# Experts' weights: eight large loads ahead of the second batch's loads, twenty-five small ones spread between its chunk loads

**Profiler page.** One profiled execution on the slowest core, in us unless ns is written; L12 is line 12 of the kernel. 1 busy time (PEld: TensorE's weight loads), 2 busy tenths in 40 slices (PEclk: granted clock), 3 DMA queues, 4 the chain that ended last, 5 costly groups with the idle time before them and its releaser, 6 DMA issues.

```text
span 1442.8 us, 58400 instructions
## 1 busy us (share of the span) xinstructions
PE 1368.4 (95%) x23408; PEld 1189.5 (82%) x23408; DVE 998.1 (69%) x2236; ACT 874.6 (61%) x920; POOL 323.4 (22%) x424
## 2 busy tenths in 40 slices
PE   4979999999999999999999999999999999997587
PEld 3868888888888888888888888888888888885586
DVE  7467677677677777777677677777777677676455
ACT  1546666666666666666666666666666666664354
POOL 3285111111111111111112111111111111111245
PEclk9999999999999999999999999999999999998698
DMA  5531222222222221222222222221222222210231
GB/s 161 168 111 33 76 77 66 76 76 63 76 76 66 76 60 52 73 76 66 76 76 65 75 76 67 75 71 44 72 75 73 69 76 71 68 40 5 62 95 62
DMA packets 72237, 105.54 MB, mean 73 GB/s; under 512 B 6966, under 2 KB 52513, under 8 KB 72194
## 3 DMA queue, kind: packets, MB, share of 16 engines
q1 hardware_dynamic: 66914, 97.52, 22.4%
q0 software_dynamic: 3584, 6.62, 1.4%
q10 hardware_dynamic: 1696, 0.80, 0.3%
HBM read 64.23 MB, written 41.60 MB: 73 GB/s over the span
## 4 chain that ended last, share of the span: by engine, by line
PE 90%; POOL 2%; SPq 2%; DVE 2%; issue 1%; DMA 1%; ACT 1%; POOLq 0%; DVEq 0%; ACTq 0%
PE ps L1200 44%; PE ps L1270 23%; PE ps L1289 19%; PE ps L1315 2%; POOL w_gu L546 1%; SPq L445 1%; POOL w_gu L544 1%; PE ps L1304 1%; PE ps L1399 1%; DMA mask_i<-mask_t 1%; PE ps L1416 1%; DVE hst_p L663 0%; SPq L410 0%; PE ps L1298 0%; SPq L399 0%
## 5 line engine op out<-in xcount | busy, mean ns | idle before, releaser
L1104 ACT ACTIVATE ex<-ps,m_bias,m_scale 120x1600 f32<-120x1600 f32 (+1 forms) x384 | 648.3, 1688 | 442.1 <-PE ps L1270 442.1
L744 DVE TENSOR_SCALAR ex<-ex 120x1600 f32<-120x1600 f32 (+1 forms) x384 | 389.4, 1014 | 163.9 <-ACT ex L1104 163.7
L1270 PE MATMUL ps<-qbd,kt 32*120 32x200 f32 (+1 forms) x6144 | 366.6, 353 | 7.8 <-POOL qbd L508 6.3
L1200 PE MATMUL ps<-wv_p,at_p 128*120 128x256 f32 (+1 forms) x2304 | 321.9, 290 | 0.0
L1200 PEld LDWEIGHTS ps<-wv_p,at_p 128*120 128x120 f32 (+1 forms) x2304 | 283.7, 182 | 33.6 <-ACT kt L1092 31.2
L1270 PEld LDWEIGHTS ps<-qbd,kt 32*120 32x120 f32 (+1 forms) x6144 | 245.6, 178 | 78.9 <-ACT ex L1104 30.9
L1200 PE MATMUL ps<-at_p,wk_p 128*128 128x362 f32 x1536 | 305.9, 342 | 0.6 <-DVE at_p L717 0.6
L1289 PE MATMUL ps<-ex,v_sb 120*17 120x100 f32 x12288 | 289.9, 250 | 3.8 <-DVE ex L744 3.8
L1289 PEld LDWEIGHTS ps<-ex,v_sb 120*17 120x17 f32 x12288 | 258.8, 98 | 36.2 <-issue 30.9
L1200 PEld LDWEIGHTS ps<-at_p,wk_p 128*128 128x128 f32 x1536 | 250.9, 190 | 32.5 <-issue 31.6
L579 POOL DMA_INDIRECT rec_d<-rec,slot_u x32 | 35.2, 1099 | 873.7 <-DVE slot_u L875 808.7
(11 more groups left out here) (151 smaller groups left out, 923.3 us busy)
## 6 DMA issues: line engine op xcount, KB each, us to landing
at_raw<-ctx_t SPq DMA_DIRECT2D x128, 361.0 KB, 3.0
rec_d<-zeros SPq DMA_DIRECT2D x32, 1040.0 KB, 5.7
recs<-rec_d SPq DMA_DIRECT2D x32, 130.0 KB, 2.1
x_all<-x SPq DMA_DIRECT2D x5, 640.0 KB, 11.8
x_in<-x SPq DMA_DIRECT2D x32, 100.0 KB
w_gu<-w_ffn SPq DMA_DIRECT2D x8, 352.0 KB, 5.4
rec_d<-rec,slot_u POOLq DMA_INDIRECT x32, 2.8
out<-y_out,dest POOLq DMA_INDIRECT x32, 2.5
```

Of the source, the lines that this page charges most:

```text
L744: dve.tensor_scalar(e, e, EXP_LO, EXP_HI, ALU.max, ALU.min).then_inc(clipped, 1)
L1104: ac.activation(ex[0:n, u % NE], sps[0:n], ACT.Exp, bias=column(m_bias, n, t, g), scale=column(m_scale, n, t, g)).then_inc(exped, 1)
L1200: last = pe.matmul(dst, lhs(a, k), rhs(b, k), start=q == 0, stop=q == len(todo) - 1)
L1270: last = pe.matmul(sps[0:n, i, m * HR * S:(m + 1) * HR * S], kt[rows, c % 2, m, o:o + n], qbd[rows, m].rearrange("p h s -> p (h s)"), star ...
```

**Starting point.**

| what | value |
|---|---|
| time, median of 3 runs | 1446.38 us (1444.45 to 1447.02) |
| profiled execution, its own time | 1444.57 us |
| its span in the trace | 1442.8 us |
| PE busy | 1368.4 us, 95% |
| DVE, ACT, POOL busy | 69%, 61%, 22% |
| mean granted TensorE clock | 0.978 |
| SP issues the 33 weight loads, 8 large ones first | 57.16 to 75.08 us |
| large weight load, median from issue to landing | 5.4 us |
| DVE ends the split of the third chunk | 66.92 us |
| SP issues the first chunk load of batch 1 | 75.60 us |
| POOL splits the first eight pieces | 76.64 to 103.48 us |
| last scores of batch 0 end | 96.23 us |
| PE ends the work of batch 0 that needs no new queries | 98.43 us |
| POOL splits the other eight pieces | 105.92 to 126.23 us |

**Reference program.**

```
# x (32,100,256), ctx (32,1444,256), 16 heads of 16, 8 experts of width 176
h = layernorm(x)
q, k, v = h@Wq.T+bq, ctx@Wk.T+bk, ctx@Wv.T+bv          # split in 16 heads
s = clip(q@k.T / 4, -50, 50); s = where(mask, s, -50)
p = softmax(s); p = p / (p.sum(-1) + 1e-8)
d = layernorm_gb(clip(rs,0,0.3) * ((p@v)@Wo.T + bo))
x = x + tanh(g_xattn) * d
z = layernorm(x); logits = z@router.T                    # top 2, softmax
out_e = (silu(z@gate_w[e].T) * (z@up_w[e].T)) @ down_w[e].T   # e = first choice
x = x + tanh(g_ffn) * weight_first * out_e
```

**Modification.** The loads of the eight large pieces stay where they were, ahead of everything that batch 1 loads. The 25 small loads move into batch 1's loop of chunk loads: behind chunk load c go the small ones number c, c+4, c+8 and so on, which makes seven, six, six and six. The one semaphore on which GpSimd waited for all 33 loads becomes two: the first eight pieces wait for the eight large loads, the other eight for the 25 small ones.

```
-        NWLOAD = sum(len(sources(k)) for k in range(SPLITS))
+        NDOWN = sum(len(sources(k)) for k in range(NGU, SPLITS))
...
-            for k in range(SPLITS):
-                for lo, hi, at, n, src in sources(k):
-                    sp.dma_start(piece(k)[1][lo:hi, at:at + n].bitcast(F32), src).then_inc(w_loaded, 16)
+            def load_part(k, part):
+                lo, hi, at, n, src = part
+                sp.dma_start(piece(k)[1][lo:hi, at:at + n].bitcast(F32), src
+                             ).then_inc(down_loaded if k >= NGU else up_loaded, 16)
+            for k in range(NGU):
+                load_part(k, sources(k)[0])
+            later = [(k, part) for k in range(NGU, SPLITS) for part in sources(k)]
...
                     load_chunk(b, c)
+                    if isinstance(b, int) and b == 1:
+                        for k, part in later[c::CPB]:
+                            load_part(k, part)
...
             def split_weights(some):
-                pool.wait_ge(w_loaded, 16 * NWLOAD)
+                if NGU in some:
+                    pool.wait_ge(down_loaded, 16 * NDOWN)
+                else:
+                    pool.wait_ge(up_loaded, 16 * NGU)
```

More of the change, by code:

```diff
@@ L261, in build @@
         wo_loaded = sem("wo_loaded")
-        w_loaded = sem("w_loaded")
+        up_loaded = sem("up_loaded")
+        down_loaded = sem("down_loaded")
         w_cleared = sem("w_cleared")
```

**Effect.** Faster: a run takes 0.51% less time than it did.

The kernel takes 1438.43 us (median of five runs, 1437.44 to 1440.10), against 1446.38 us (1444.26 to 1447.02) before. The ratio is 0.9949 with a 95% interval of 0.9937 to 0.9960, so it is faster by 0.5%. The profiled executions took 1438.43 and 1444.57 us, with spans of 1436.6 and 1442.8 us: the two traces have 6.2 us between them to account for, not the 7.95 us between the medians, because the profiled execution of before took 1.8 us less than the median of its runs. By the interval of the ratio the gain is 5.8 to 9.1 us.

The account below looks back on a forecast made before the run. The prediction took PE to bound the kernel and summed 6.3 + 2.7 + 1.5 - 0.7 - 0.8 = 9.0 us gained, all on PE's path. It expected 1437.4 us, with a range of 1433.5 to 1441.5.

Parts of the forecast that it names:

- the 1.5 us counted for the earlier chunk load: Third stretch of batch 0: chunk load issued near 67.5 instead of 75.6 us, stretch falls to about 10.0 us, 1.5 gained.
- The splitting starts near 66.7 us: GpSimd, waiting for the eight large loads alone, starts splitting near 66.7 instead of 76.64 us and ends near 94 to 95.
- The queries are built before PE ends batch 0: Border of batches 0 and 1: GpSimd has batch 1's queries ready before PE finishes batch 0, removing PE's 6.32 us wait.
- the 6.3 us: PE's wait at the border of batches 0 and 1 for queries GpSimd builds after splitting eight pieces; claimed to go entirely.
- the 2.7 us of slow clock: PE's cold restart after the border gap, clock 0.51 for 5.45 us; claimed to go, gaining 2.7 us.
- 0.7 and 0.8 us lost to a slower DVE: DVE slower while GpSimd splits: 0.7 us lost in batch 0's second chunk, perhaps 0.8 in batch 1's first.
- nearly all of its idle time near the change: Claim that PE's idle time near the change comes nearly all at the border of batches 0 and 1, 6.32 us.
- The rival that would have made it slower: Small loads behind each chunk load delay later chunks; PE waits about 5.4 us at three chunks, near 1453 us; slower: chance 0.02.

**Why the prediction was right, and where a size was off.**

**The main cause, and it was shown.** The gain comes from GpSimd starting to split the first eight weight pieces 7 us earlier, because it no longer waits for the 25 small loads; the queries of batch 1 stand behind those pieces in GpSimd's program, and PE can't begin batch 1 without them. With the separate semaphores alone, and all loads issued in their old order, the kernel took 1437.29 us, a ratio of 0.9944 (0.9931 to 0.9958), the whole gain. With the loads moved but GpSimd held back to its old start, it took 1445.10 us, a ratio of 1.0002 (0.9993 to 1.0011), nothing.

**The forecast time** was 1437.4 us, 9.0 us less than before, in a range of 1433.5 to 1441.5. It came to 1438.43 us, 7.95 less. The reasoning named the right wait, PE standing for queries that GpSimd builds behind its splitting, and the right cure. But the size of the gain at the border between the batches was too high, and the 1.5 us counted for the earlier chunk load were not on the path at all. The closeness of the number is partly luck: the two traces differ by 6.2 us, so there the forecast was 2.8 us too high, and the difference of 7.95 between the medians hides most of that.

**"The splitting starts near 66.7 us" was the mis-sized term.** It started at 69.58 us. The prediction added the median time to landing of one large load, 5.4 us, to the end of the issues at 61.0 us; that gives 66.4, and it said 66.7. GpSimd waits for the last of eight: the eight loads of 352 KB needed 11.96 us from the first issue to GpSimd's start, and the slowest of them landed 8.6 us after its own issue, the median one 5.6 us. From 58.87 to 67.96 us the DMA engines were 98% busy and moved 327 GB/s; at that rate the 2816 KB of the eight loads alone take about 8.6 us, an estimate from these two numbers. Putting the 1040 KB zeroing of the scratch in DRAM, which is issued right behind them, after the chunk loads shortened the 11.96 us to 11.17 only, so the zeroing is not the reason for most of it.

**"The queries are built before PE ends batch 0, so the 6.3 us and the 2.7 us of slow clock go" therefore failed in part.** GpSimd built them from 97.47 us, and PE was through at 96.05. PE's wait fell from 6.32 to 3.77 us. Behind it the clock was still partly low, 0.63 over 4.62 us where it had been 0.51 over 5.45: the reduction is 0.83 us. The whole cost of the low clock had also been put a little too high: the same 28 matmuls took 3.09 us at full clock when seven pieces instead of eight stood ahead of the queries, so it was 2.4 us before, not 2.7, and 1.5 us are left. Of the 9.0 us forecast for these two terms, 3.4 came.

**"1.5 us from the earlier chunk load, 0.7 and 0.8 us lost to a slower DVE" was wrong both in its sizes and in its path.** A stretch is PE's work on one chunk, and a batch has four. The third stretch of batch 0 gained 2.17 us and the fourth 0.61. The two stretches that were to lose did not: the second of batch 0 took 9.32 us against 9.34, with GpSimd splitting beside it, and the first of batch 1 took 10.90 against 11.75, the gain being the clock's. The prediction had read the 10.01 us of the fourth stretch, with DVE busy all of it, as the price of sharing with GpSimd. But in the changed kernel DVE is busy 9.37 us of a 9.37 us stretch with GpSimd busy 9.21 us beside it, and PE doesn't stop. The 10.01 us came from the late chunk, which left DVE behind; with the chunk in time DVE just keeps up. With the loads moved and GpSimd held back, the same stretch took 9.43 us with GpSimd busy for 9.19 of it. Counted so, the prediction had 5.6 us too much at the gap and 2.8 us too little in the stretches, and half of the error cancelled. But these are not two separate gains: PE began batch 1 when the queries were there, so what the stretches gained made the gap longer by as much. The prediction's "nearly all of its idle time near the change" also left this out: of PE's 9.0 us of idle time in batch 0 and at its end, 6.3 were at the border and 2.3 in these two stretches.

**The rival that would have made it slower, small loads delaying the chunk loads they stand among and PE waiting 5.4 us at each of three chunks,** did not show: DVE's idle time for chunk loads over the whole kernel is 0.0 us after, 5.4 before. The issues of all 33 weight loads, 18 us in one piece before, are now spread over 42 us (57.62 to 99.54), and no chunk came late.

**Why the two gains don't add.** The start of batch 1 is the later of two chains: PE and DVE through batch 0, and GpSimd through eight pieces and the queries. Before, GpSimd's chain was the later by 6.32 us, so shortening the other was worth nothing: with GpSimd held to its old start, stretches three and four were 2.8 us shorter, the gap was 2.8 us longer, and batch 1 began 46.33 us behind batch 0, as before. With the semaphores alone GpSimd stands 3.34 us for PE, the gap is gone, and the late chunk's cost, hidden until then, comes out: the third stretch takes 13.49 us and the fourth 10.16, with a low clock of their own. With both, the chunk's cost goes (13.49 to 9.37) and a gap of 3.77 us with its slow clock comes back. So beside the separate semaphores the moved loads change the time by nothing that can be measured: the ratios are 0.9944 (0.9931 to 0.9958) without them and 0.9949 (0.9937 to 0.9960) with them.

**The gap that is left** can be closed: with seven pieces ahead of the queries instead of eight, PE had no gap, and the kernel took 1435.54 us, a ratio of 0.9934 (0.9921 to 0.9948), whose interval overlaps that of the change. It won 4.9 us by the end of batch 1's first chunk and gave 1.7 back in the third, where GpSimd's later work met a full DVE. GpSimd was late there in part because the moved piece had to wait 3.03 us for the small loads.

**What to carry to other kernels.**

One semaphore over a group of loads makes the first user wait for the last load: count separately what is used separately, before moving any load. Where an in-order engine does background work ahead of something that the bottleneck engine needs, the start of the bottleneck's next stage is the end of that work, and what is saved elsewhere ahead of it only lengthens the wait. For a wait on several loads, read the longest time to landing and the bytes in front of it, not the median of one. The changed kernel still breaks the first rule: GpSimd waits for all eight large loads before it splits the first piece, though the fastest of them landed 2.9 us after its issue. A count for each piece was not tried.

**What the runs showed of the hardware that was not expected.**

**DVE and GpSimd take turns in some of their instructions.** In the changed kernel, with GpSimd splitting (start, length, engine, line, operation):

```profile
80.73 1.86 POOL L557 TENSOR_TENSOR w_gu<-w_gu 128x704 fp32r<-128x704 f32 x1
80.97 2.48 DVE L755 TENSOR_SCALAR ex<-ex 120x1600 f32<-120x1600 f32 x1
82.54 1.53 POOL L555 CAST w_gu<-w_gu 128x704 fp32r<-128x704 f32 x1
83.37 0.68 DVE L736 TENSOR_TENSOR v_sb<-ps,bv_sb 120x512 f32<-120x512 f32 x1
83.97 0.98 DVE L755 TENSOR_SCALAR ex<-ex 120x1600 f32<-120x1600 f32 x1
84.16 2.36 POOL L557 TENSOR_TENSOR w_gu<-w_gu 128x704 fp32r<-128x704 f32 x1
```

The clip of DVE takes 0.98 us when GpSimd's subtraction starts after it (83.97), and 2.48 when the subtraction began 0.24 us before it (80.97); then it ends 0.9 us after the subtraction has ended. GpSimd's cast, 0.77 us alone, takes 1.53 behind a clip, and its subtraction 2.36 instead of about 1.7. These lengths roughly fit a wait for the whole of the other's instruction. DVE's addition of the bias to a tile from PSUM is not lengthened: 0.68 us beside GpSimd's cast (83.37), and 0.69 with GpSimd idle (58.35). The Trainium skill, in "SBUF — State Buffer", section "🔬 SBUF: two separate sides", describes the port pair shared by the two engines as an exclusive lock: when a GpSimd instruction meets a DVE one of certain kinds, the first to start has the pair for its whole length, and the other blocks. This trace agrees. What was not expected is that this cost PE nothing in stretches of 9.4 us. When DVE had other work beside (10.76 us busy of 10.86, with seven pieces ahead of the queries), the stretch was 1.7 us longer; that the sharing alone did this is not shown.

**The clock was low after short pauses too.** With the semaphores alone PE stopped only twice in a row, for 1.59 and 1.51 us with 0.88 us of matmuls between, and the granted clock was 0.79 in the 3.86 us that hold the second pause and 0.77 in the 3.90 us behind them: between 89 and 92 us it was 0.50, the lower of its two levels (1.2 of 2.4 GHz). In the scores there the 16 matmuls took 1.71 us instead of 0.95. In the kernel before, two pauses of 1.16 and 0.62 us, again with 0.88 us between, left it at 1.00. After a single pause of 2.68 us (the zeroing moved) the clock was 0.63 over 4.60 us, as after 3.77 us in the changed kernel (0.63 over 4.62), and after 9.10 us 0.50 over 5.56 us. In the changed kernel the fall came late: the clock was 1.00 all through the pause of 3.77 us, and 0.50 only from about 0.5 us after PE had begun again, from 100.30 to 103.50 us. A pause's own length understates its price, and two short ones can cost as one.
